# Latent attention in six slots instead of eight: the order of transfers, row maxima and attention changed

## The edit

The eight slots become two groups projected, two more projected with maxima threaded between, and four attention slots. Each head has a semaphore of its own: `score` waits for the three transfers of its head, the transfers are issued head by head, and the chunks of the maxima are ordered by head for the two widest row tiles. Maxima alone with projections are now 13 chunks (group 0 and two of group 1). The 31 others are threaded through the attention by the table AT: 16 in slot 0, 11 in slot 1, 4 in slot 2, none in slot 3. The maxima of groups 0 and 1 alone use three banks in turn in place of four; beside attention it is two, as before. The first `shift` no longer waits for the maxima done alone; the second one does. The maxima of group 0 are placed by ScalarE's queue, the others at slot position 6 in place of 3. The products that keep TensorE going before the first attention slot go from 27 to 15; the 8 ahead of the first `shift` stay. The frames of the stacks and the value tile are filled by GpSimd before the low parts of groups 0 and 1. Values are projected and placed before the attention begins.

```diff
-    max_chunks = by_width(((3, 1), (2, 1), (1, 2), (0, 4)))
+    stacked = [[p.sem(f"{name}_stacked{g}_{h}") for h in range(HG)] for g in range(NG)]
+    max_chunks = [(t, range(h, h + 1)) for h in range(HG) for t in (3, 2)] + [(1, range(0, 2)), (1, range(2, 4)), (0, range(HG))]
-    SCORE_ALONE = (0, 1, 3, 4)
-    SCORE, SHIFT, PROJ, MIX, BACK, Y = (0, 1), (2, 3, 4), (5, 6), 2, 6, 7
+    ALONE = N + 2
+    AT = ((2, 2, 2, 2, 1, 1, 1, 1, 1, 1, 2), (1,) * N, (1, 1, 1, 1) + (0,) * (N - 4), (0,) * N)
+    first = [ALONE + sum(sum(n) for n in AT[:g]) for g in range(NG)]
+    TURN_AT = (6, 6, 6)
+    SCORE, SHIFT, PROJ, MIX, VALUE, BACK, Y = (0, 1), (4, 3, 2), (5, 6), 2, 4, 6, 7
+    SCORE_ALONE = SCORE + (3,)
...
         @block.sync
+            for g in range(NG):
+                wait(sp, "q_high", g + 1)
+                wait(sp, "k_high", g + 1)
+                for h in range(HG):
+                    if g == NG - 1 and h == 1:
+                        place_peak(sp, 1)
+                    stack(sp, g, 0, h)
+                    wait(sp, "q_low", g + 1)
+                    stack(sp, g, 2, h)
+                    if g >= 2:
+                        wait(sp, "k_low", g + 1)
+                        stack(sp, g, 1, h)
+            place_peak(sp, 2)
+            place_peak(sp, 3)
...
         @block.tensor
-                        if not attends and g >= 2:
-                            p.keep_running(bank[Y], 22 if g == 2 else 5)
-                        wait_stacked(pe, u + 3)
+                if t == TT - 1:
+                    wait_stack(pe, g, heads)
...
-                        wait(pe, "q_low", NG)
-                        wait(pe, "maxed", N * 3)
+                if g == 0 and j == 0:
+                    pe.wait_ge(S["v_placed"], 1)
+                if g == 0 and j == 1:
+                    wait(pe, "maxed", ALONE)
+                if g == 0 and j == 2:
+                    wait(pe, "q_low", NG)
...
+            project(2, 0)
+            project(2, 1)
+            for h in range(HG):
+                p.keep_running(bank[Y], 6 if h == 0 else 2)
+                score(2 * h)
+                score(2 * h + 1)
+                if h in (0, 1):
+                    project(2, 2 + h)
+                if h == 2:
+                    mix(2)
+            value()
+            for m in range(2 * HG, N):
+                score(m)
+            project(3, 0)
+            project(3, 1)
+            turn_value()
+            p.keep_running(bank[Y], 3)
+            turn_peak(0)
+            project(3, 2)
+            score(N)
+            project(3, 3)
+            mix(3)
+            for m in range(N + 1, ALONE):
+                score(m)
+            for g in range(NG):
+                m = first[g]
                 for j in range(N):
...
+                    for _ in range(AT[g][j]):
+                        score(m)
+                        m += 1
+                    if g + 1 < NG and j == TURN_AT[g]:
+                        turn_peak(g + 1)
```

More of the change, by code:

```diff
@@ L1079, in latent_attention, with wait, wait_stack @@
+    def wait(eng, sem, value):
+        if value > 0:
+            eng.wait_ge(S[sem], value)
+    def wait_stack(eng, g, heads=range(HG)):
+        for h in heads:
+            eng.wait_ge(stacked[g][h], 16 * len(PARTS))
+    PARTS = (0, 2, 1)
+    max_chunks = [(t, range(h, h + 1)) for h in range(HG) for t in (3, 2)] + [(1, range(0, 2)), (1, range(2, 4)), (0, range(HG))]
     by_width = lambda tiles: [(t, range(h, h + n)) for t, n in tiles for h in range(0, HG, n)]
-    max_chunks = by_width(((3, 1), (2, 1), (1, 2), (0, 4)))
@@ L1081, in latent_attention @@
     exp_chunks = by_width(((0, 1), (1, 1), (2, 2), (3, 4)))
     N = len(exp_chunks)
+    assert N == len(max_chunks)
     exps_of = [sum(t <= k for t, _ in exp_chunks) for k in range(TT)]
     CUT = 2
-    SCORE_ALONE = (0, 1, 3, 4)
-    SCORE, SHIFT, PROJ, MIX, BACK, Y = (0, 1), (2, 3, 4), (5, 6), 2, 6, 7
-    last_in = lambda j, banks: max(i for i in range(N) if i % len(banks) == j % len(banks))
[L1089 to L1096, removed]
@@ new lines, in stack, with place_peak @@
+    def stack(eng, g, i, h):
+        eng.dma_start(stacks[g][L1 * i:L1 * (i + 1), :, h, :].bitcast(F32), stack_parts[g % 2][i][L1 * h:L1 * (h + 1)].bitcast(F32))\
+            .then_inc(stacked[g][h], 16)
+    def place_peak(eng, g):
+        wait(eng, "peak_taken", g + 1)
+        for s in range(2):
+            eng.dma_start(qs[g][3 * L1 + s:3 * L1 + s + 1, :, :].bitcast(F32).rearrange("p h (t q) -> p (h t) q", t=TT),
+                          peakT[s * HG * TT:(s + 1) * HG * TT, :].bitcast(F32)).then_inc(S["peak_placed"], 16)
@@ L1121, in _ @@
         def _(pool):
[L1122 to L1128, removed]
-                    pool.wait_ge(S["framed"], i + 1)
[L1131 to L1165, removed]
@@ L1166, in _, with frame, sum_q @@
-            slots(pool, slot)
+            g_ = nc.gpsimd
+            frames = [(val[:], 0.0), (val[:, :, :, HD1:HD1 + 1], 1.0)] + [(ks[i][3 * L1:ROWS, :, :].bitcast(F32), 1.0) for i in range(NG)]
+            def frame(part):
+                for i in part:
+                    g_.memset(*frames[i]).then_inc(S["framed"], 1)
+                    pool.wait_ge(S["framed"], i + 1)
+            def sum_q(g):
+                wait(pool, "roped", TT * g + 2)
+                wait(pool, "mixed", g)
+                g_.tensor_tensor(qr[:, :], rope[:, 0, :], rope[:, 1, :], ALU.add).then_inc(S["q_summed"], 1)
@@ L1168, in _ @@
+            frame(range(0, 4))
+            low_k(0)
+            wait(pool, "k_low", 1)
+            frame(range(4, 6))
+            low_k(1)
+            for g in (2, 3):
+                sum_q(g)
+                sum_k(g)
+                low_k(g)
+            for g in range(NG):
+                if g == 1:
+                    g_.tensor_tensor(p.XB[:], p.XB[:], w["cprojb"][:, :].unsqueeze(1).to_broadcast([P, TT, D]), ALU.add)
+                cut(g, 0)
+                cut(g, 1)
         @block.sync
@@ L1169, in _ @@
         def _(sp):
[L1170 to L1187, removed]
@@ L1337, in _, with project, value @@
-            slots(pe, slot)
+            def project(g, n):
+                wait(pe, "roped", TT * g + n - 1)
+                columns = slice(g * P, (g + 1) * P)
+                for i, (weight, token) in enumerate(SPLIT):
+                    last = nc.tensor.matmul(bank[PROJ[n % 2]][:, :], p.to_latent[weight][:, n, columns],
+                                            p.XT_parts[token][:, :], start=(i == 0), stop=(i == len(SPLIT) - 1))
+                last.then_inc(S["projected"], 1)
+            def value():
+                for i, (weight, token) in enumerate(SPLIT):
+                    last = nc.tensor.matmul(bank[VALUE][:, :], p.to_value[weight][:, :], p.XT_parts[token][:, :],
+                                            start=(i == 0), stop=(i == len(SPLIT) - 1))
+                last.then_inc(S["valued"], 1)
@@ new lines, in turn_value, with mix @@
+            def turn_value():
+                pe.wait_ge(S["vT"], 1)
+                for t in range(TT):
+                    last = nc.tensor.transpose(bank[VALUE][:, t * P:(t + 1) * P], vT[:, t * P:(t + 1) * P], p.ident[:, :])
+                last.then_inc(S["v_turned"], 1)
+            def mix(g):
+                wait(pe, "q_summed", g + 1)
+                wait(pe, "q_low", g)
+                nc.tensor.matmul(bank[MIX][:, :], p.wqkT[:, :], qr[:, :], start=True, stop=True).then_inc(S["mixed"], 1)
@@ new lines, in score @@
+            def score(m):
+                g, j = divmod(m, N)
+                t, heads = max_chunks[j]
+                o, nk = bank[score_bank[m]], (t + 1) * P
+                if t == TT - 1:
+                    wait_stack(pe, g, heads)
+                wait(pe, "maxed", 1 + max((i for i in range(m) if score_bank[i] == score_bank[m]), default=-1))
+                for n, h in enumerate(heads):
+                    nc.tensor.matmul(o[:, n * nk:(n + 1) * nk], qs[g][0:3 * L1, h, t * P:nk], ks[g][0:3 * L1, h, 0:nk],
+                                     start=(n == 0), stop=False)
+                diagonal = o[:, 0:len(heads) * nk].rearrange("p (h k) -> p h k", k=nk)[:, :, t * P:nk]
+                nc.tensor.matmul(diagonal, p.ident_b[:, :], p.causal_b[:, :].unsqueeze(1).to_broadcast([P, len(heads), P]),
+                                 start=False, stop=True).then_inc(S["scored"], 1)
@@ new lines, in turn_peak, with shift @@
+            def turn_peak(g):
+                wait(pe, "split", g + 1)
+                wait(pe, "peak_taken", g)
+                nc.tensor.transpose(bank[PEAK[g]][0:2 * HG * TT, 0:P], peak_parts[:, :, :].rearrange("p s i -> p (s i)"), p.ident[:, :])\
+                    .then_inc(S["peak_turned"], 1)
+            def shift(g, j):
+                k, heads = exp_chunks[j]
+                o, nq = bank[SHIFT[j % 3]], T - k * P
+                if g == 0 and j == 0:
[4 more added lines that the diff above has]
```

(160 more changed lines are left out.)

280 lines of the change are left out of this document (49 added, 231 removed).

## The program it belongs to

```python
def _L1_attn_ref(x, c_attn_w, c_attn_b, q2l_w, q2l_b, kv2l_w, kv2l_b, l2o_w, l2o_b, wqk_w, wqk_b, cproj_w, cproj_b):
    ...
    q_lat = q_lat * cos + _rotate_half(q_lat) * sin
    k_lat = k_lat * cos + _rotate_half(k_lat) * sin
    q_for_k = q_lat @ wqk_w.T + wqk_b
    att = jnp.einsum('bhql,bhkl->bhqk', q_for_k, k_lat) * L ** (-0.5)
    causal = jnp.tril(jnp.ones((T, T), dtype=bool))
    att = jnp.where(causal[None, None], att, -jnp.inf)
    att = jax.nn.softmax(att, axis=-1)
    y_lat = jnp.einsum('bhqk,bhkl->bhql', att, v_lat)
    y = y_lat @ l2o_w.T + l2o_b
    y = y.transpose(0, 2, 1, 3).reshape(B, T, C)
    return y @ cproj_w.T + cproj_b
```

## Where the time went without the edit

| | us |
|---|---|
| median of 3 runs | 312.29 (309.66 to 312.37) |
| the profiled execution | 311.0 |
| its span on the slowest core (4) | 309.4 |
| spans of the 8 cores | 302.5 to 309.4 |
| busy TensorE / VectorE / ScalarE / GpSimd | 269.8 / 219.6 / 119.3 / 74.8 |
| `maximum` on VectorE, x44 | 26.7 |
| `keep_running` on TensorE, x219 | 56.8 |

### One profiled run, no edit

The page is one execution under the profiler, slowest core; times in us unless marked ns, Lnnn a source line. Parts: engine busy times, 40 slices in busy tenths (PEclk is TensorE's granted clock), DMA queues, the critical chain, the costliest instruction groups (busy, mean ns, idle before and its releaser), DMA issues. The chain is left out here.

```text
span 309.4 us, 4780 instructions; the slowest of 8 cores (302.5 to 309.4 us)
## 1 busy us (share of the span) xinstructions
PE 269.8 (87%) x1655; PEld 194.1 (63%) x1655; DVE 219.6 (71%) x621; ACT 119.3 (39%) x223; POOL 74.8 (24%) x95
## 2 busy tenths in 40 slices
PE   8969979998999989999999993889969998979940
PEld 3536867988765578888888871545545554455440
DVE  3987470899996999898989996676994563016660
ACT  1562134434531517344454521310225466733600
POOL 3441034246612910000000000085640211100220
PEclk9999995999999999999999998799997999999995
DMA  6975899500000000000000000076668000000001
GB/s 186 216 218 107 242 284 345 204 1 1 2 0 3 0 0 3 0 0 2 0 0 3 1 2 0 0 186 149 142 146 197 1 4 2 2 1 0 3 0 42
DMA packets 15695, 20.86 MB, mean 67 GB/s; under 512 B 3600, under 2 KB 9888, under 8 KB 15664
## 3 DMA queue, kind: packets, MB, share of 16 engines
q1 hardware_dynamic: 14880, 19.37, 23.0%
q10 hardware_dynamic: 784, 1.11, 1.6%
HBM read 13.86 MB, written 0.26 MB: 46 GB/s over the span
## 5 line engine op out<-in xcount | busy, mean ns | idle before, releaser
L89 PE MATMUL bank<-ballast 128*128 128x512 bf16 x219 | 56.8, 408 | 3.5 <-DVE own_la_latent_peak L1401 1.8
L89 PEld LDWEIGHTS bank<-ballast 128*128 128x128 bf16 x219 | 22.2, 105 | 28.7 <-issue 9.7
L1401 DVE TENSOR_REDUCE own_la_latent_peak<-bank 128x1 f32<-128x512 f32 (+3 forms) x44 | 26.7, 637 | 10.7 <-PE bank L1246 10.3
L887 PE MATMUL bank<-own_w_raw,own_ffn_product 128*128 128x128 f32 x256 | 33.7, 277 | 0.0
L887 PEld LDWEIGHTS bank<-own_w_raw,own_ffn_product 128*128 128x128 f32 x256 | 32.3, 191 | 1.6
L935 ACT ACTIVATE own_ffn_silu<-bank 128x512 f32<-128x512 f32 x32 | 18.8, 598 | 34.9 <-PE bank L858 33.2
L1360 ACT ACTIVATE own_la_prob<-bank 128x512 f32<-128x512 f32 (+1 forms) x44 | 23.1, 559 | 18.2 <-PE bank L1270 12.7
L858 PE MATMUL bank<-XT_high,own_w_high 128*128 128x512 f32 x64 | 28.2, 441 | 1.1 <-PEq L160 0.4
L858 PE MATMUL bank<-XT_high,own_w_low 128*128 128x512 f32 x64 | 25.2, 394 | 0.0
L858 PE MATMUL bank<-XT_low,own_w_high 128*128 128x512 f32 x64 | 25.0, 391 | 0.0
L1162 POOL TENSOR_TENSOR own_la_parts<-own_la_kr,own_la_parts 128x512 fp32r<-128x512 f32 x2 | 2.5, 1272 | 92.3 <-ACT own_la_parts L1373 92.3
(11 more groups left out here) (327 smaller groups left out, 561.3 us busy)
## 6 DMA issues: line engine op xcount, KB each, us to landing
own_w_raw<-in_ffn_w SPq DMA_DIRECT2D x8, 768.0 KB, 12.9
own_la_stack<-own_la_parts SPq DMA_DIRECT2D x20, 128.0 KB, 2.6
own_la_stack<-Z SPq DMA_DIRECT2D x20, 128.0 KB, 2.4
X<-in_x SPq DMA_DIRECT2D x8, 256.0 KB, 6.9
w_wk<-in_wk SPq DMA_DIRECT2D x1, 512.0 KB, 7.0
w_wqT<-in_wqT SPq DMA_DIRECT2D x1, 512.0 KB, 7.2
w_wv<-in_wv SPq DMA_DIRECT2D x1, 512.0 KB, 7.0
w_wo<-in_wo SPq DMA_DIRECT2D x1, 512.0 KB, 7.3
```

The source lines that it names most:

```text
L89: self.nc.tensor.matmul(bank[:, :], self.ballast[:, 0:P], self.ballast[:, :], start=True, stop=True)
L887: last = nc.tensor.matmul(o[:, of_tile], product[n % PRODUCTS][:, of_tile], down[:, e, c, :], start=(c == 0 and t == 0), stop=(c == FC - 1 ...
L1401: v.tensor_reduce(peak[:, heads[0]:heads[0] + n, t], bank[banks[j % len(banks)]][:, 0:n * nk].rearrange("p (h k) -> p h k", h=n), AX, ALU. ...
```

## Timing with the edit

Run time went down by 1.1%.

The changed kernel took 306.20 us (median of 26 runs, lowest 303.09), beside 312.08 us for the kernel before (median of 26 runs, lowest 306.58). The ratio is 0.9893, with a 95% interval of 0.9852 to 0.9933: 312.08 x 0.0107 = 3.3 us less, and by the interval 2.1 to 4.6 us. The ratio rests on the runs near the fastest of each kernel alone, which leaves out more of the slower runs of the kernel before than of the changed one, so the medians of all runs lie further apart, by 5.9 us. The spans of the single cores say more than either.

The account below looks back on a forecast made before the run. VectorE was taken to bound the stage ahead of the attention, TensorE the attention slots. First shift 10 us earlier less 4.4 us given back is 5.6, nearly 6 us off 312.3: forecast 306.5 us, range 302.5 to 310.

Parts of the forecast that it names:

- 10 us earlier: Ahead of the attention: the first shift comes about 10 us earlier, after 0.7 us the other way for placing values.
- 4.4 us given back: In the attention: 3.4 us for 9 more chunks beside it, plus about 1 us at the start of slot 0.
- Nine maxima fewer ahead of the attention: Stage ahead of the attention, bound by VectorE: 9 of 22 maxima leave it, 9 x 0.633 = 5.7 us less.
- A maximum beside the attention: Attention slots, bound by TensorE: each chunk costs 4.2 / 11 = 0.38 us; nine more give back 3.4 us.
- slot 0 would lose about 1 us: Start of slot 0: two maxima per exponential on two banks make TensorE wait for VectorE, about 1 us lost.
- The first score coming earlier by head-wise transfers: Ahead of group 0's maxima: the first score comes earlier, saving 2.5 of VectorE's 3.77 us idle.
- The shorter wait ahead of the first shift: Before the first shift: no wait for the last maximum, keep-going products beside VectorE's work; about 2.5 us saved.
- Placing the values in front: Ahead of the attention: placing the values moves there, costing 0.7 us by estimate.
- The forecast's strongest way to the other side: Before the first shift: 12 fewer products, clock halves into slot 0, group 0's placing ends last; 314 us. Over 1% slower: 0.06.

## Looking back

### Why the prediction was right, and where its steps missed

The main cause: three waits or stages ahead of the attention got shorter, so that it can begin 8.7 us earlier, and of that 4.2 us are given back because it takes 40.9 us and no longer 36.7. The attention is four slots, one for each group of four heads, and in each of them the `shift` products give the scores less their maximum; its length is counted from the first `shift` to the start of the last. On cores with a full clock the first shift moved from 228.0 to 219.3 us, the last from 264.7 to 260.2 us; 4.5 us are left. Undoing one thing at a time shows which part earned them on such cores. Transfers issued part by part and all heads of a group waited for: end of attention 2.3 us later. The first shift waiting for the maxima ahead of it: 1.7 us later. All 22 maxima ahead of the attention again: 1.0 us later. The three add to 5.0 us, near the 4.5 measured. So on a core that keeps its clock most of the gain is waits that went, and not the work that moved.

A typical core tells a second part of it. Its span (the median of all cores over many runs) is 304.2 us before and 299.1 us after. It is 302.3 us with all 22 maxima ahead again, 302.7 with the transfers part by part, and 300.9 with the first shift waiting. That is 3.2, 3.6 and 1.8 us for the three, 8.6 together where the whole change is worth 5.1, so these do not add. In the profiled executions each of the three undone changes let TensorE's clock fall in or behind this stage, on six, four and three of the eight cores, and on none in the changed kernel. With all 22 maxima ahead and the clock kept by a few products of constants, a typical core is back at 299.3 us (3 runs; the changed kernel has 299.5 in the same series). Moving the maxima was thus worth little in itself and about 3 us through the clock.

The forecast was 306.5 us, from a sum of 10 us earlier less 4.4 us given back, and the median came out at 306.2 us. That it came so near is in part luck. The ratio of the two kernels, 0.9893, is a smaller gain, 3.3 us by the median before, with 4.6 us as the end of its interval, so the forecast gain of nearly 6 us lies above it; on cores with a full clock 4.5 us were left of 5.6. Point by point:

- Nine maxima fewer ahead of the attention were counted as 5.7 us, by 0.633 us each. Right: with all 22 ahead the first shift came 6.1 us later.
- A maximum beside the attention was priced at 0.38 us, from a slot with 11 of them (11.90 us) against one with none (7.70 us). This was too low: with the nine ahead again the attention took 35.9 us against 40.9, so each of the nine cost 5.0 / 9 = 0.56 us. Alone it costs 0.63 us. An average over a slot had been taken for the price of one more in a slot that already had 11. The 0.56 is itself a mean of two prices: the five more in slot 0, which had 11, cost 0.76 us each (10.22 to 14.02 us), the four in slot 2, which had none, 0.32 us each (7.70 to 8.99 us). So the forecast price is near for slot 2, and in slot 0 a maximum costs more than the 0.63 us that it took alone. The threading by itself is nearly a draw on cores with full clock. An order with fewer maxima in slot 0 and more in slot 2 was not tried.
- That slot 0 would lose about 1 us because it starts with two maxima per exponential on two banks was wrong as a reason. Spread as 1, 2, 1, 2, 1, 2, 2, 1, 2, 1, 1 the same 16 maxima left the attention at 41.0 us. The sum of 4.4 us given back came near the measured 4.2 by luck: the price per maximum was too low, this reason added 1 us that has another source, and the attention also got shorter by something that the forecast did not count. With 11 maxima beside each of slots 0 and 1, as before, it took 35.9 us in the new order and 36.7 in the old. The turning of the values, which stood in slot 0 before and is now ahead of it, is not the reason: slot 0 took 10.30 us in the old order and 10.22 in the new, while slot 1 went from 11.89 to 11.35 us and slot 2 from 7.94 to 7.70. What shortened those two stays open.
- The first score coming earlier by head-wise transfers was counted as 2.5 of 3.77 us idle. Right: undoing it brought 2.78 us of idle time back ahead of the first maximum and cost 2.3 us at the end, and on four of eight cores the clock fell as well (on one of them TensorE was busy 0.06 of 3.00 us, and then had a mean clock of 0.78 and 0.65). The Trainium skill, DMA: Bandwidth & Descriptors, section "Why a DMA increments its semaphore by 16 and not by 1", advises a semaphore for each slot in flight instead of one for a whole stream, for the sake of correctness. Here a semaphore for each head, reached when its three transfers have landed, is also what lets TensorE start on the first head while the others are still on their way.
- The shorter wait ahead of the first shift was counted as 2.5 us; it brought 1.7. The wait alone is 1.82 us. The rest was meant to come from the 8 products that keep TensorE going ahead of the first shift no longer taking 3.30 us, which they do only where the clock is low; at full clock they take 1.89 us either way.
- Placing the values in front was counted as 0.7 us the other way, by estimate. This was not tried by itself. Undone one at a time, the three shortened parts put the first shift back by 6.1, 2.3 and 1.6 us, 10.0 in all, where the whole change moved it by 8.7; the 1.3 us between hold the values, and whatever the three share. How they divide is open.
- The forecast's strongest way to the other side was that the changed kernel, with 12 products fewer to keep TensorE going, would lose its clock ahead of the attention. The opposite holds. From 208 to 222 us its clock was 1.00 on all eight cores, and the kernel that loses it is the one before, on three of its cores (0.86 to 0.91 from 222 to 234 us). With all 22 maxima ahead, TensorE was busy only 1.74 of 3.00 us while VectorE worked them off, then its clock fell to 0.50, and the 8 products took 3.4 to 3.6 us on five of eight cores (2.4 on a sixth); the first shift came 2.6 us later on one of them than on a core that kept its clock. One product of constants ahead of each of the last 8 score chunks kept the clock at 1.00 on all eight cores and the products at 1.89 us. So the threading also spares a typical core the fall, since TensorE no longer waits beside VectorE for so long. The wait is not the whole of it, as two cores waited as long and kept their clock. The Trainium skill, TensorE: Matmul & The Clock Gate, part 1 on the clock gate, says that the array's clock is halved when the engine is idle and that activity releases it. The trace agrees as to the two levels: 1.00 ahead of the waiting, and 0.50 behind it on the cores that lost it.

What stays open: which of TensorE's and VectorE's waits on each other sets the 14.0 us of slot 0 (the attention to the first group, with 16 maxima), where TensorE is busy 12.67 and VectorE 10.07 us, was not isolated. Against the same slot with 11 maxima (10.2 us, TensorE busy 9.86) it lasts 3.8 us longer for 2.8 us more of TensorE's busy time.

### What to carry to other kernels

Before work is moved from a stage bound by one engine to a stage bound by another, price one more unit in the place where it will go, and not the average unit that is there already: here 0.76 us in a slot that had 11 maxima and 0.32 us in one that had none, against 0.63 us where they came from and a forecast of 0.38. Look first for waits that cover more than they need: one semaphore for twelve transfers where the first product needs three, and a first product that waits for a whole stage whose banks it does not use, were worth 2.3 and 1.7 us, while moving nine maxima was worth 1.0 on cores that kept their clock. Then ask what a wait does to the clock of the engine that waits: that was worth about 3 us more to a typical core, and 8 short products in the gaps bought the same. Where the metric is the slowest of several cores, compare cores in the same state of their clock, stage by stage, and find where a late core became late; the totals here differed by 5 us from core to core within one execution, for a reason 140 us ahead of the stage that was changed.

### What the runs showed of the hardware that had not been expected

Cores that run the same program with the same work differ in their clock: with the 22 maxima ahead of the attention, five had 0.50 at some point of the stretch from 221 to 226 us and two had 1.00, after waits of the same length (TensorE busy 1.74 to 1.94 of 3.00 us on the five, 1.75 and 1.79 on the two). A few short products in the gaps, 8 in all, were enough to keep it on all eight.

And the core that sets the time is late long before the changed stage. Over the eight profiled executions of this case, 14 of 64 cores started their first latent projection at 192.9 to 196.0 us, and the other 50 at 188.0 to 190.5. All 14 had a mean clock of 0.83 or 0.91 from 40 to 60 us, in the first layer, and all 50 had 1.00 there. In the changed kernel's execution the clock of the late core was 0.61 from 45 to 50 us and 0.71 from 50 to 55 us; it stayed about 5 us behind from then on. What lets the clock fall there was not looked into.
